# One transformer block on eight cores: round 2's key and value products placed ahead of the first output product

## The chip, the cores and the metric

The kernel runs on the 8 cores of one Trainium2 chip. Every core runs the same program on one sample of the batch of 8 and shares nothing with the others but the chip's memory. The metric is the device time in microseconds (us) of the slowest core. A core has a matrix engine (PE in the profile), a vector engine (DVE), a scalar engine (ACT), GpSimd (POOL), and SyncE (SP), which here only issues transfers. Each engine works through its own list of instructions in the order in which they are written, and waits on semaphores for the others.

## What is computed

The reference, cut to what matters here. Each core takes one of the 8 samples: x is 4096 x 1024 in float32.

```python
mod = (silu(c) @ wmod).reshape(8, 6, 1, -1)
sa, ca, ga, sb, cb, gb = (mod[:, k] for k in range(6))
ga = (2 * (ga >= 0) - 1) * maximum(abs(ga), 0.25)
gb = (2 * (gb >= 0) - 1) * maximum(abs(gb), 0.25)

h = layernorm(x) * (1 + ca) + sa
# 16 heads of 64, a cumulative sum over the 4096 rows
cross, diag, extra = cexp(h @ k1 + p1), cexp(h @ k2), cexp(h @ k3)
values = h @ value_weight
num = cumsum(cross * values) * cexp(p2) * extra + values * diag
den = cumsum(cross) * cexp(p2) * extra + diag
x = x + ga * ((num / den) @ output_weight)

h = layernorm(x) * (1 + cb) + sb
# light feed-forward on all rows, heavy one on the 1024 rows that a router picks
x = x + gb * ffn(h)
```

## The kernel before

All programs are written out by hand, one for each engine, with the order of the lines as the only schedule. The 4096 rows are 32 chunks of 128 rows. Phase one is a loop over `c`, here called round c, which takes chunk c through the attention part. The second phase is the feed-forward part, and the change doesn't touch it.

In round c the matrix engine does, in this order: `key_proj(c)` (key products of chunk c, into the bank `pTOT`), `val_proj(c, 0, 4)` (first half of the value products, into `pVA` and `pVB`), `key_sums(c)` (cumulative sums of the gates), `carry_on(c - 1)` (completes the running sum with the previous chunk), `val_proj(c, 4, 8)`, `heads_turn(c - 1)` (turns the weighted heads of chunk c - 1, into `pX` and `pCR`), `turn(c + 1)` (turns the next normalized chunk, into `pT`), `cumulate(c)` (into `pCA` and `pCB`), and `out_project(c - 1)` (16 products with the output weights `OWb`: 8 into `pX`, then 8 into `pCR`).

The vector engine does in round c: `gates(c)` (four small operations on the key products), `residual_b(c - 2)` (adds `pCR` to the second half of a chunk of x), the `shares_...` steps (denominators and their inverse, with the statistics of a later chunk in between), `second_mean(c - 2)`, `weighted(c)` (`cvt`), `own_part(c)` and `past_part(c)` (the tiles `t2` and `t1`, both in `big`), statistics, and `residual_a(c - 1)` (adds `pX` to the first half). The scalar engine does `exps(c)` on the gates, `normed(c + 1)` (the tile `hbf`), `heads_out(c - 1)` (`pX` and `pCR` into `outT`, printed as `ob`), and `turned(c + 1)` (`pT` into `hT`).

The output weights have to be multiplied with the gain `ga` before their first use. `out_gain` forms the gain from a product done in round 1, and `out_fold(blocks)` multiplies blocks of `OWb` by it, 128 x 1024 values each, 8 blocks in all. It raises the semaphore `folded` once for each block. `out_project(0)` waits for block j before its product j:

```python
if half == 0 and c == 0:
    e.wait_ge(S["folded"], j + 1)
```

`pX` and `pCR` are used by turns for the turned heads and for the output product, so `heads_turn(c)` with c above 0 waits until `residual_a(c - 1)` and `residual_b(c - 1)` have read them (semaphores `xh_a` and `xh_b`). `val_proj(c, 0, 4)` waits for `own_part(c - 1)` (`t2`), and `key_sums(c)` waits for the exponentials of `gates(c)`. `residual_a(c)` waits for `o_a`, `residual_b(c)` for `o_b`, which `out_project(c)` raises at the end of its first and of its second half. From round 3 to 8 the matrix engine ends a round with `mod_rows`, products with other columns of `wmod`, which are loaded while the rounds run.

Of the kernel before, what the change touches and what calls it, by code (L numbers as in the profile page):

```python
# [17 lines left out]
NCH = 32  # L18
# [791 lines left out]
def dve_program(e, T, S, nc):  # L810
# [106 lines left out]
    def out_fold(blocks):  # L917
        for s in blocks:
            w = T["OWb"][:, s * 1024:(s + 1) * 1024]
            e.wait_ge(S[f"ow{s // 2}"], 16)  # L920
            e.scalar_tensor_tensor(w, w, 2.0, T["v_GAb"], ALU.mult, ALU.mult).then_inc(S["folded"], 1)  # L921
# [79 lines left out]
    def shares_close(c):  # L1001
        e.wait_ge(S["den_s"], 4 * c + 4)
        if c > 0:
            e.wait_ge(S["t1"], c)
            e.wait_ge(S["t2"], c)
        e.tensor_tensor(T["ab"].rearrange("p (k h) -> p k h", k=2), T["dw"].rearrange("p (k h) -> p k h", k=2),
                        T["rd"].unsqueeze(1).to_broadcast([128, 2, 16]), ALU.mult).then_inc(S["ab"], 1)
# [41 lines left out]
    for c in range(NCH):  # L1049
        ahead = STATS_AT[c][0] if STATS_AT[c] else None  # L1050
        gates(c)
        if c >= 2:
            residual_b(c - 2)
        if PRE_AT < c <= PRE_AT + NPRE:
            second_shift(c - PRE_AT - 1)
        shares_open(c)
        if ahead is not None:
            first_half(ahead, 0)
        shares_past(c)
        if ahead is not None:  # L1060
            first_half(ahead, 1)
        shares_own(c)
        if c >= 2:
            second_mean(c - 2)
        for n in SQUARES_AT[c]:
            first_mean(n)
        if ahead is not None:
            first_merge(ahead)
        shares_inverse(c)
        if c == MOD_AT + 2:  # L1070
            scale_row()
        shares_close(c)
        if c == 3:
            first_shift(RSTD_AT[c])
        weighted(c)
        if c == 1:
            out_gain()
            out_fold(range(0, 2))
        own_part(c)
        past_part(c)  # L1080
        if c == 1:
            out_fold(range(2, 8))
        for n in STATS_AT[c][1:]:
            first_stats(n)
        if c in RSTD_AT and c > 3:
            first_shift(RSTD_AT[c])
        if PRE_AT <= c < PRE_AT + NPRE:
            second_scale(c - PRE_AT)
        for n in SCORE_AT[c]:
            score(n)  # L1090
        if c >= 1:
            residual_a(c - 1)
        if c == MOD_AT + 4:
            shift_row()
        if c in (MOD_AT + 5, MOD_AT + 6):
            gain_row(c - MOD_AT - 5)
# [85 lines left out]
def pe_program(e, T, S):  # L1182
# [49 lines left out]
    def val_proj(c, lo, hi):  # L1232
        if lo == 0 and c > 0:
            e.wait_ge(S["t2"], c)
        for j in range(lo, hi):
            e.matmul(T["pVA"], T["hT"][:, j * 128:(j + 1) * 128],  # L1236
                     T["WVb"][:, j * 1024: j * 1024 + 512], start=(j == 0), stop=(j == 7))
            m = e.matmul(T["pVB"], T["hT"][:, j * 128:(j + 1) * 128],  # L1238
                         T["WVb"][:, j * 1024 + 512: (j + 1) * 1024], start=(j == 0), stop=(j == 7))
        if hi == 8:  # L1240
            m.then_inc(S["vals"], 1)
# [31 lines left out]
    def out_project(c):  # L1273
        for half, (bank, done) in enumerate((("pX", "o_a"), ("pCR", "o_b"))):
            for j in range(8):
                if half == 0 and (j == 0 or j >= 4):
                    e.wait_ge(S["oTe"], 8 * c + max(4, j + 1))
                if half == 0 and c == 0:
                    e.wait_ge(S["folded"], j + 1)
                m = e.matmul(T[bank], T["outT"][:, j * 128:(j + 1) * 128],  # L1280
                             T["OWb"][:, j * 1024 + half * 512: j * 1024 + half * 512 + 512],
                             start=(j == 0), stop=(j == 7))
            m.then_inc(S[done], 1)
# [22 lines left out]
    for c in range(NCH):  # L1306
        key_proj(c)
        val_proj(c, 0, 4)
        key_sums(c)
        if c > 0:  # L1310
            carry_on(c - 1)
        val_proj(c, 4, 8)
        if c == 1:
            e.wait_ge(S["wga"], 64)
            for half in range(2):
                mod_rows("ga", half, T["pX"] if half == 0 else T["pCR"]).then_inc(S["ga_mm"], 1)
            e.wait_ge(S["ga_ev"], 2)
        if c > 0:
            heads_turn(c - 1)
        if c + 1 < NCH:  # L1320
            turn(c + 1)
        cumulate(c)
        if c > 0:
            out_project(c - 1)
        if MOD_AT <= c < MOD_AT + 6:
            k = c - MOD_AT
            name = ("cb", "sb", "gb")[k // 2]
            e.wait_ge(S["w" + name], 64)
            e.wait_ge(S["hTe"], c + 2)
            mod_rows(name, k % 2, T["pT"].bitcast(F32)).then_inc(S["mod_mm"], 1)  # L1330
# [189 lines left out]
```

## Time and profile before

| | us |
|---|---|
| median of 3 runs | 881.9 (880.14 to 929.98) |
| the profiled execution, device time | 884.11 |
| span of its slowest core (core 7) | 882.5 |
| spans of the other cores | 877.5 to 882.2 |
| PE busy | 751.0 |
| DVE busy | 504.4 |
| ACT busy | 418.0 |

The profile is one execution, taken on every core. The span runs from a core's first instruction to its last. The device time of that execution is 1.6 us above the span of its slowest core. The median comes from other executions. The views below are of core 7 unless a group says otherwise, and all times in them count from the start of that core's span.

### The profile page before, as it was taken

The numbers are of one execution on the slowest core, as the hardware profiler recorded it, in microseconds if no ns is written. First come the engines' busy times: TensorE is split into PE (matmuls) and PEld (weight loads), VectorE is DVE, ScalarE is ACT, GpSimd is POOL, SyncE is SP. The second block draws the span as 40 slices with busy tenths as digits, with TensorE's granted clock in tenths as the row PEclk, the third lists the DMA queues.
The fourth block names the chain that finished last, engine by engine and source line by source line (L and its number), as shares of the span: only waits on it lengthen the run. The fifth ranks groups of instructions, "written<-read, shape, count | busy, mean of one in ns | idle before, by whom it ended". The sixth has DMA issues, their size and how long they took to land.

```text
span 882.5 us, 15333 instructions; the slowest of 8 cores (877.5 to 882.5 us)
## 1 busy us (share of the span) xinstructions
PE 751.0 (85%) x4674; PEld 370.3 (42%) x4674; DVE 504.4 (57%) x1362; ACT 418.0 (47%) x802; POOL 82.6 (9%) x136
## 2 busy tenths in 40 slices
PE   0745788999999999999578787679999999999995
PEld 0722344544555555454233333224444444444442
DVE  3326777888778879999968998886510201000010
ACT  1123265877878876776655666455034200233000
POOL 7021000000000000000101111111220001000001
PEclk9999799999999999999879999899999999999998
DMA  8999996247100000000513699883999312200113
GB/s 163 169 161 166 240 237 168 97 140 98 30 1 1 2 1 14 25 25 26 179 36 137 130 228 230 194 183 154 204 201 162 91 25 38 34 1 1 25 24 48
DMA packets 37617, 90.20 MB, mean 102 GB/s; under 512 B 5409, under 2 KB 5665, under 8 KB 37538
## 3 DMA queue, kind: packets, MB, share of 16 engines
q0 software_dynamic: 21216, 44.31, 33.0%
q1 hardware_dynamic: 16130, 44.90, 14.5%
q8 instruction: 40, 0.66, 0.3%
q14 instruction: 39, 0.32, 0.1%
q10 hardware_dynamic: 192, 0.02, 0.0%
HBM read 95.75 MB, written 31.46 MB: 144 GB/s over the span
## 4 chain that ended last, share of the span: by engine, by line
PE 54%; DVE 20%; issue 15%; DMA 5%; ACT 2%; POOL 1%; DVEq 1%; ACTq 0%; another core or an unknown queue 0%; POOLq 0%
PE pX L1417 6%; PE pCR L1417 6%; DMA WVb<-WV 5%; PE pVA L1236 4%; PE pCR L1280 4%; PE pVB L1238 4%; PE pX L1280 4%; PE pCA L1432 3%; PE pVA L1432 3%; PE pCB L1433 3%; PE pVB L1433 3%; DVE cvt L1014 2%; DVE cvt L1015 1%; PE pX L1354 1%; DVE big L978 1%
## 5 line engine op out<-in xcount | busy, mean ns | idle before, releaser
L1236 PE MATMUL pVA<-WVb,hT 128*128 128x512 bf16 x256 | 98.5, 385 | 0.3 <-DVE big L1023 0.3
L1238 PE MATMUL pVB<-WVb,hT 128*128 128x512 bf16 x256 | 98.0, 383 | 0.0
L1280 PE MATMUL pX<-OWb,ob 128*128 128x512 bf16 x256 | 63.0, 384 | 9.6 <-DVE OWb L921 8.0
L1173 DVE TENSOR_TENSOR h<-pVA,Rb 128x512 f32<-128x512 f32 x4 | 2.8, 692 | 109.0 <-PE pVB L1435 109.0
L1280 PE MATMUL pCR<-OWb,ob 128*128 128x512 bf16 x256 | 62.2, 387 | 0.0
L1417 PE MATMUL pX<-OWb,x 128*128 128x512 bf16 x256 | 60.5, 379 | 0.0
L1417 PE MATMUL pCR<-OWb,x 128*128 128x512 bf16 x256 | 60.5, 379 | 0.0
L660 ACT ACTIVATE WVb<-pX,hcol 128x512 bf16<-128x512 f32 x16 | 11.0, 687 | 90.1 <-PE pX L1417 90.1
L531 ACT ACTIVATE ob<-pX,bvF 128x128 bf16<-128x128 f32 x128 | 36.4, 367 | 24.7 <-PE pX L1264 24.7
L1280 PEld LDWEIGHTS pX<-OWb,ob 128*128 128x128 bf16 x256 | 24.8, 97 | 42.8 <-issue 13.9
L623 ACT COPY OWb<-pT 128x1024 bf16<-128x1024 bf16 x32 | 32.3, 1010 | 20.7 <-PE pT L1342 17.9
L487 ACT ACTIVATE hbf<-x,nb,rs 128x1024 bf16<-128x1024 f32 x32 | 39.7, 1239 | 3.9 <-DVE nb L876 3.7
L978 DVE SCALAR_TENSOR_TENSOR big<-x,nm,Rb 128x1024 bf16<-128x1024 f32 x32 | 40.9, 1278 | 0.7 <-DVE nm L960 0.4
L382 POOL TENSOR_SCALAR n2g<-n2c 128x1 f32<-128x1 f32 x32 | 7.0, 218 | 360.6 <-ACT big L546 207.1
L1280 PEld LDWEIGHTS pCR<-OWb,ob 128*128 128x128 bf16 x256 | 25.4, 99 | 31.2 <-issue 2.0
L1417 PEld LDWEIGHTS pX<-OWb,x 128*128 128x128 bf16 x256 | 24.9, 98 | 30.6 <-issue 0.9
L1417 PEld LDWEIGHTS pCR<-OWb,x 128*128 128x128 bf16 x256 | 25.0, 98 | 30.2
L531 ACT ACTIVATE ob<-pCR,bvF 128x128 bf16<-128x128 f32 x128 | 37.1, 397 | 0.0
L1236 PEld LDWEIGHTS pVA<-WVb,hT 128*128 128x128 bf16 x256 | 25.1, 98 | 28.4 <-issue 1.4
L1123 DVE TENSOR_TENSOR OWb<-pT,hcol 128x1024 bf16<-128x1024 bf16 x4 | 4.9, 1220 | 55.5 <-PE pT L1379 55.5
L1238 PEld LDWEIGHTS pVB<-WVb,hT 128*128 128x128 bf16 x256 | 25.2, 98 | 26.8 <-issue 0.8
L494 ACT COPY hT<-pT 128x1024 bf16<-128x1024 bf16 x32 | 33.9, 1058 | 5.1 <-PE pT L1220 5.1
(337 smaller groups left out, 1800.3 us busy)
## 6 DMA issues: line engine op xcount, KB each, us to landing
x<-x_in SPq DMA_DIRECT2D x32, 512.0 KB, 12.3
y<-x SPq DMA_DIRECT2D x32, 512.0 KB, 8.7
x<-hw POOLq DMA_DIRECT2D x8, 2048.0 KB, 26.4
x<-wmod POOLq DMA_DIRECT2D x24, 512.0 KB, 49.0
d_h<-ob SPq DMA_DIRECT2D x20, 256.0 KB, 2.4
WVb<-WV POOLq DMA_DIRECT2D x4, 512.0 KB, 44.2
OWb<-OW POOLq DMA_DIRECT2D x4, 512.0 KB, 68.2
d_lw<-lw POOLq DMA_DIRECT2D x2, 1024.0 KB, 17.3
```

Source lines behind the costliest of these rows:

```text
L487: e.activation(T["hbf"], xrow(T, c), AF.Identity, bias=T["nb1"][:, c:c + 1], scale=T["rs1"][:, c:c + 1]).then_inc(S["hn"], 1)
L494: e.copy(T["hT"], T["pT"]).then_inc(S["hTe"], 1)
L531: e.activation(T["outT"][:, b * 128:(b + 1) * 128], bank[:, (b % 4) * 128:(b % 4 + 1) * 128], AF.Identity, bias=T["bvF"][:, b:b + 1]).then ...
L623: e.copy(T["hTg"][g % 2].rearrange("p (k n) -> p k n", k=8)[:, :, t * 128:(t + 1) * 128], T["pT"].rearrange("p (k n) -> p k n", k=8)).then ...
L978: e.scalar_tensor_tensor(T["jkD"], xrow(T, c), T["nm"][:, c:c + 1], T["Rb"], ALU.add, ALU.mult, accum_out=T["s_sb"][:, c:c + 1]).then_inc( ...
L1014: e.tensor_tensor(heads(T["cvA"], 8), heads(T["pVA"], 8), per_head(T["crbf"][:, 0:8], 8), ALU.mult)
L1236: e.matmul(T["pVA"], T["hT"][:, j * 128:(j + 1) * 128], T["WVb"][:, j * 1024: j * 1024 + 512], start=(j == 0), stop=(j == 7))
L1238: m = e.matmul(T["pVB"], T["hT"][:, j * 128:(j + 1) * 128], T["WVb"][:, j * 1024 + 512: (j + 1) * 1024], start=(j == 0), stop=(j == 7))
L1280: m = e.matmul(T[bank], T["outT"][:, j * 128:(j + 1) * 128], T["OWb"][:, j * 1024 + half * 512: j * 1024 + half * 512 + 512], start=(j == ...
L1417: m = e.matmul(T["w1ps"][b % 2], T["v_hw1b"][:, at: at + 128], T["hTg"][j][:, s * 512:(s + 1) * 512], start=(s == 0), stop=(s == 7))
L1432: e.matmul(pa, lhs, T["v_hw2b"][:, b * 1024: b * 1024 + 512], start=(b == 0), stop=False)
L1433: e.matmul(pb, lhs, T["v_hw2b"][:, b * 1024 + 512:(b + 1) * 1024], start=(b == 0), stop=False)
```

## The change

The matrix engine keeps `out_project(0)` back: it leaves the end of round 1 and goes behind `val_proj(2, 4, 8)`, so that the key and value products of chunk 2 come first. `turn(3)` goes right behind it, ahead of `heads_turn(1)`. The vector engine does blocks 2 and 3 of the fold behind `past_part(1)`, then `gates(2)`, and then blocks 4 to 7. `residual_a(0)`, `residual_b(0)` and `second_mean(0)` stand together in round 2, between `shares_close(2)` and `weighted(2)`. The scalar engine's and GpSimd's lists are the same, and so are the transfers of SyncE.

```diff
@@ vector engine
         gates(c)
-        if c >= 2:
+        if c == 2:
+            out_fold(range(4, 8))
+        if c > 2:
             residual_b(c - 2)
...
         shares_own(c)
-        if c >= 2:
+        if c > 2:
             second_mean(c - 2)
...
         shares_close(c)
+        if c == 2:
+            residual_a(0)
+            residual_b(0)
+            second_mean(0)
         if c == 3:
             first_shift(RSTD_AT[c])
         weighted(c)
...
         if c == 1:
-            out_fold(range(2, 8))
+            out_fold(range(2, 4))
...
-        if c >= 1:
+        if c >= 2:
             residual_a(c - 1)
@@ matrix engine
         val_proj(c, 4, 8)
+        if c == 2:
+            out_project(0)
+            turn(3)
...
             heads_turn(c - 1)
-        if c + 1 < NCH:
+        if c + 1 < NCH and c != 2:
             turn(c + 1)
         cumulate(c)
-        if c > 0:
+        if c > 1:
             out_project(c - 1)
```

On the matrix engine, the first place is the seam of rounds 1 and 2. `pT` is written by the turn of chunk 2, `pCA` and `pCB` by `cumulate(1)`, `pTOT` by `key_proj(2)`. Before:

```order
L1220 MATMUL pT<-idb,hbf 128x128 x8
L1270 MATMUL pCA<-cvt,Ub 128x512
L1271 MATMUL pCB<-cvt,Ub 128x512
L1280 MATMUL pX<-OWb,ob 128x512 x8
L1280 MATMUL pCR<-OWb,ob 128x512 x8
L1227 MATMUL pTOT<-K123f,hT 128x48 x8
L1229 MATMUL pTOT<-kbrow,ones1b 128x48
L1236 MATMUL pVA<-WVb,hT 128x512
```

The same seam now, where the row `x8` of `key_proj(2)` follows `cumulate(1)` at once:

```order
L1226 MATMUL pT<-idb,hbf 128x128 x8
L1276 MATMUL pCA<-cvt,Ub 128x512
L1277 MATMUL pCB<-cvt,Ub 128x512
L1233 MATMUL pTOT<-K123f,hT 128x48 x8
L1235 MATMUL pTOT<-kbrow,ones1b 128x48
L1242 MATMUL pVA<-WVb,hT 128x512
L1244 MATMUL pVB<-WVb,hT 128x512
```

The sixteen rows of the output product have left this place. They now stand between the last two value products of round 2 and the heads of chunk 1, with the turn of chunk 3 behind them:

```order
L1242 MATMUL pVA<-WVb,hT 128x512
L1244 MATMUL pVB<-WVb,hT 128x512
L1286 MATMUL pX<-OWb,ob 128x512 x8
L1286 MATMUL pCR<-OWb,ob 128x512 x8
L1226 MATMUL pT<-idb,hbf 128x128 x8
L1269 MATMUL pX<-idb,big 128x128
L1270 MATMUL pX<-idb,big 128x128
```

Behind the value products came the heads at once, before the change; now both banks are first filled and must be read once more.

On the vector engine, the place is from `past_part(1)` (L1029) to `shares_own(2)`. L921 is a fold of one block, L966 to L972 are `gates(2)`, L948 and L954 the two halves of the residual. Before:

```order
L1029 TENSOR_TENSOR big<-pCB,ab 128x512
L921 SCALAR_TENSOR_TENSOR OWb<-OWb,x 128x1024 x6
L948 SCALAR_TENSOR_TENSOR x,sm<-pX,x 128x512
L966 TENSOR_TENSOR kk<-pTOT,p1s 128x16
L968 TENSOR_SCALAR kk<-pTOT 128x32
L970 TENSOR_SCALAR kk<-kk 128x16
L972 TENSOR_TENSOR kk<-kk,p2s 128x16
L954 SCALAR_TENSOR_TENSOR x,sm<-pCR,x 128x512
L985 TENSOR_TENSOR dc<-pTOT,run 128x16
```

Now:

```order
L1029 TENSOR_TENSOR big<-pCB,ab 128x512
L921 SCALAR_TENSOR_TENSOR OWb<-OWb,x 128x1024 x2
L966 TENSOR_TENSOR kk<-pTOT,p1s 128x16
L968 TENSOR_SCALAR kk<-pTOT 128x32
L970 TENSOR_SCALAR kk<-kk 128x16
L972 TENSOR_TENSOR kk<-kk,p2s 128x16
L921 SCALAR_TENSOR_TENSOR OWb<-OWb,x 128x1024 x4
L985 TENSOR_TENSOR dc<-pTOT,run 128x16
```

The gates have moved ahead of four of the folds, and both halves of the residual have left this stretch. They come back behind the shares (L1006), ahead of the weighted values (L1014):

```order
L999 RECIPROCAL rd<-dc 128x16
L1006 TENSOR_TENSOR ab<-dw,rd 128x32
L948 SCALAR_TENSOR_TENSOR x,sm<-pX,x 128x512
L954 SCALAR_TENSOR_TENSOR x,sm<-pCR,x 128x512
L960 TENSOR_SCALAR nm<-sm 128x1
L1014 TENSOR_TENSOR cvt<-pVA,crbf 128x512
```

So `weighted(2)` now stands behind the whole residual of chunk 0.

## Rows read from the trace of the kernel before

**Rows 1.** The page, costliest groups: busy and mean, idle before, and its releaser.

```profile
L1280 PE MATMUL pX<-OWb,ob 128*128 128x512 bf16 x256 | 63.0, 384 | 9.6 <-DVE OWb L921 8.0
```

**Rows 2.** Timeline of PE, rounds 1 and 2: start, us, instruction, idle before and releaser.

```profile
85.07 0.38 PE L1280 MATMUL pX<-OWb,ob 128*128 128x512 bf16 x1 [1.57 <-DVE OWb L921]
...
95.79 3.62 PE L1280 MATMUL pCR<-OWb,ob 128*128 128x512 bf16 x8
99.20 0.46 PE L1227 MATMUL pTOT<-K123f,hT 128*128 128x48 bf16 x8
...
101.46 0.17 PE L1251 MATMUL pTOT<-crbf,Ub 128*128 128x16 bf16 x1
```

**Rows 3.** Timeline of DVE, from the folds to the shares of round 2.

```profile
86.58 0.68 DVE L1023 TENSOR_TENSOR big<-pVB,ab 128x512 bf16<-128x512 f32 x1
...
88.37 6.89 DVE L921 SCALAR_TENSOR_TENSOR OWb<-OWb,x 128x1024 bf16<-128x1024 bf16 x6
96.10 0.69 DVE L948 SCALAR_TENSOR_TENSOR x<-pX,x 128x512 f32<-128x512 f32 x1 [0.84 <-PE pX L1280]
...
99.90 0.18 DVE L966 TENSOR_TENSOR kk<-pTOT,p1s 128x16 f32<-128x16 f32 x1 [3.10 <-PE pTOT L1229]
...
100.61 0.69 DVE L954 SCALAR_TENSOR_TENSOR x<-pCR,x 128x512 f32<-128x512 f32 x1
```

**Rows 4.** Timeline of DVE, from the shares of round 2 to round 3.

```profile
101.86 0.17 DVE L985 TENSOR_TENSOR dc<-pTOT,run 128x16 f32<-128x16 f32 x1 [0.55 <-PE pTOT L1253]
...
104.38 0.69 DVE L1014 TENSOR_TENSOR cvt<-pVA,crbf 128x512 bf16<-128x512 f32 x1
...
110.29 0.18 DVE L966 TENSOR_TENSOR kk<-pTOT,p1s 128x16 f32<-128x16 f32 x1
```

**Rows 5.** Timeline of ACT: turned chunk 2, and the exponentials of round 2.

```profile
84.28 1.06 ACT L494 COPY hT<-pT 128x1024 bf16<-128x1024 bf16 x1
100.78 0.22 ACT L501 ACTIVATE crbf<-kk 128x16 bf16<-128x16 f32 x1 [15.44 <-DVE kk L970]
```

**Rows 6.** Timeline of PE, end of round 2, and start of round 3's last product.

```profile
105.81 0.38 PE L1270 MATMUL pCA<-cvt,Ub 128*128 128x512 bf16 x1 [0.62 <-DVE cvt L1015]
...
107.97 1.89 PE L1280 MATMUL pCR<-OWb,ob 128*128 128x512 bf16 x8
109.70 0.36 PE L1227 MATMUL pTOT<-K123f,hT 128*128 128x48 bf16 x8
...
122.06 1.89 PE L1208 MATMUL pT<-x 128*128 128x512 bf16 x8
```

**Rows 7.** Window of the folds: us, busy of PE, PEld, DVE, ACT, POOL, granted clock, DMA.

```profile
84.00:99.40 15.40, 7.87 (x21) 2.22 (x22) 11.96 (x14) 1.34 (x3) 0.00 (x0) 0.56 1.06 229
```

**Rows 8.** Timeline of PE on core 0: output products of rounds 1 and 3.

```profile
90.86 2.80 PE L1280 MATMUL pCR<-OWb,ob 128*128 128x512 bf16 x8
...
112.80 3.24 PE L1280 MATMUL pX<-OWb,ob 128*128 128x512 bf16 x8 [1.01 <-ACT ob L531]
```

**Rows 9.** SyncE's load behind its wait for the `cb` columns: core 7, core 0.

```profile
115.77 2.36 SPq L271 DMA_DIRECT2D x<-x_in  x3
114.57 1.69 SPq L271 DMA_DIRECT2D x<-x_in  x3
```

**Rows 10.** Two of the cores: span and mean granted clock.

```profile
core 5: 877.5 us, clock 0.972
...
core 7: 882.5 us, clock 0.970
```

**Rows 11.** PE, key products of rounds 3 and 31: core 5, then core 7.

```profile
105.56 0.19 PE L1229 MATMUL pTOT<-kbrow,ones1b 1*128 1x48 bf16 x1
410.07 0.19 PE L1229 MATMUL pTOT<-kbrow,ones1b 1*128 1x48 bf16 x1
...
109.99 0.19 PE L1229 MATMUL pTOT<-kbrow,ones1b 1*128 1x48 bf16 x1
414.64 0.19 PE L1229 MATMUL pTOT<-kbrow,ones1b 1*128 1x48 bf16 x1
```

## The prediction

> **What bounds the kernel now.** I read the page's costliest groups first. The output products (L1280) take 63.0 us in one bank alone, and behind their idle time of 9.6 us stands one releaser above all: the folds, L921, with 8.0 us [rows 1]. All 8 waits lie in one place, the first output product, so I read that place in the timelines of the matrix and the vector engine.
>
> On the matrix engine, `out_project(0)` starts at 85.07, and its second half at 95.79 [rows 2]. In between it runs 8 products, one for each block that the vector engine releases. The second half then takes 3.62 us where the same 8 products take 1.89 us in round 2 [rows 2, 6]. The reason is in the window of the folds: granted clock 0.56 on average, so mostly the lower of the two levels, 1.2 GHz and not 2.4 [rows 7]. `key_proj(2)` starts only at 99.20.
>
> On the vector engine, six folds in a row take 6.89 us, 1.15 us each. Then it stands idle 0.84 us for the first half and 3.10 us for the key products of chunk 2, which are queued behind the output product [rows 3]. It gets a further 0.55 us of idle time before the shares [rows 4]. So for about 10 us the matrix engine waits for the vector engine, and then the vector engine waits for the matrix engine. Neither is the bound of the whole stretch; the order is.
>
> Whether time won here reaches the end is to be read from the cores, since they pass this place at different times. The key products of round 3 come at 105.56 on core 5 and 109.99 on core 7, a difference of 4.43 us. In round 31 it is 4.57 us [rows 11], and in the spans 5.0 us [rows 10]. An earlier start of round 3 is thus carried on nearly one for one. The stretch behind is bound by its own chain and not by arrivals at fixed times.
>
> **The change, part by part.** I follow core 7, the slowest.
>
> Folds and gates. `past_part(1)` ends and the folds begin at 88.37 [rows 3]. Two blocks: 88.37 + 2 x 1.15 = 90.7. `gates(2)` takes 100.61 - 99.90 = 0.7 us, to 91.4. Four folds take 4.6 us, to 96.0. The gates' cost to the last four folds, 0.7 us, is free if the matrix engine is not yet at block 5 when it is due. That is so here: below, it reaches the output product only after 94.
>
> Key and value products. `hT` of chunk 2 is ready at 84.28 + 1.06 = 85.3 [rows 5], so `key_proj(2)` runs from there, and `gates(2)` at 90.7 finds it done. `val_proj(2, 0, 4)` must wait for `own_part(1)` (`t2`), which ends at 86.58 + 0.68 = 87.3 [rows 3]. Its 8 products take 1.7 us at the upper clock, or 3.4 us at the lower. Either way they end by 90.7. This first half is hidden wholly under folds.
>
> A new wait. `key_sums(2)` needs the exponentials of `gates(2)`. In the old round, the exponential came 100.78 + 0.22 - 99.90 = 1.1 us behind the start of the gates, and the key sums 101.46 - 99.90 = 1.56 us behind it, held by value products too [rows 2, 3, 5]. These are the two bounds. I take the middle, since the first is without the handover to the matrix engine and the second has the value products in it: 90.7 + 1.3 = 92.0. The matrix engine idles up to 1.3 us here, and behind this wait are queued the carry, the second half of the value products, and the output product. Those who wait for these are `weighted(2)` and the residual, which come after 98 on the vector engine.
>
> Clock. From 92.0 the matrix engine has dense work. How soon does the clock rise? On core 7 the second half of `out_project(0)` ran dense from 95.79 and all 8 of its products ran at the low clock, (99.20 - 95.79) / 8 = 0.43 us each; on core 0 the same 8 took only 2.80 us [rows 2, 8], so the clock rose inside them. I take both ends. Low clock until 96: carry and value products are 10 products, 4.3 us, to 96.3. High clock from 92: 10 x 0.22 = 2.2 us, to 94.2.
>
> Output product. In the low case all folds are done at 96.3, and the 16 products take 2 x 1.73 us at the upper clock [rows 6], to 99.8, visible to the waiting engine at about 100.0. In the high case it starts at 94.2, waits for the last block at 96.0, ends its first half at 96.4 and its second at 98.2. The 8 waits that cost 8.0 us thus shrink to less than one. What is late next is the vector engine.
>
> Vector engine. From the shares to the weighted values it took 104.38 - 101.86 = 2.5 us [rows 4]. That stretch starts at 96.0 now and ends at 98.5, with the key sums long there. Then come both residual halves, 0.7 us each [rows 3], to 99.9, and the mean, which waits for the result just written. A small operation takes 0.17 to 0.18 us (L985, L966), so I bound it by that and by twice that. High case: `weighted(2)` at 100.1 instead of 104.38 [rows 4], a gain of 4.3 us. Low case: the second residual half waits for 100.0, ends at 100.7, and `weighted(2)` starts at 101.0, a gain of 3.4 us. Here the residual stands in front of `weighted(2)`, a new wait on the vector engine; all of round 2's parts and `cumulate(2)` are queued behind it.
>
> The turns. `turn(3)` needs `hbf`, for which the scalar engine has the time from the exponentials at 92 to the end of the output product; it was idle for 15.44 us around this place [rows 5]. `heads_turn(1)` needs the residual's reads, at 99.2 and at the latest 100.7, and so stands ahead of `cumulate(2)`, which comes 1.4 us behind the start of the weighted values (105.81 - 104.38). That is the order and about the spacing of the old round, where the heads went over into `outT` in that time. From `cumulate(2)` to `key_proj(3)` it was 3.9 us [rows 6], and from the weighted values to `gates(3)` 5.9 us of unbroken work [rows 4]. Both move as they are.
>
> The rest of the kernel has the same operations in the same order, and costs nothing new. The total work of each engine is unchanged; only idle time goes.
>
> **Sum.** The gain lies between 3.4 and 4.3 us, and I take 3.8 us. Against the profiled execution that is 884.1 - 3.8 = 880.3 us. That execution stands 2.2 us above the median of 881.9 us, whose runs I am to forecast, so 881.9 - 3.8 = **878.1 us**.
>
> **A page on the clock.** The rows show that single products with waits between them, 8.0 us in total, came with the lower level [rows 1, 7]. The Trainium skill, TensorE: Matmul & The Clock Gate (section "HAM oscillation — how this bites in real kernels"), says that groups of matmuls with waits between them can fall back to the half-rate clock each time, and pay for it in each group. It speaks against this change, which puts a wait of 2 us before the value products of chunk 2, one of about 1.3 us between their halves, and one for the residual before the turned heads. The third rival below is this rule at work.
>
> **Rivals.** First: a low-clock stretch appears in a later round of the slowest core. On core 0, the first half of round 3's output product took 3.24 us where 1.89 is usual [rows 8], though its order is that of core 7. Where such a stretch falls differs by core, and the change moves everything by 4 us. It costs 3.24 - 1.89 = 1.4 us: 878.1 + 1.4 = 879.5. For it speaks that the time is the maximum over eight cores; against it, that the runs before drew the same lots. Chance 0.22.
>
> Second: nothing is gained. If the clock stays low until the end of `out_project(0)`, the 16 products take 6.8 us from 96.3, to 103.2; the second residual half ends at 103.9, the mean at 104.3, and `weighted(2)` starts where it did. The same comes out if the gates or the key sums are held by something that I don't see. Time 881.9. Against it speaks core 0, with its 2.80 us. Chance 0.12.
>
> Third, and on the other side: the clock stays low beyond that, because the turned heads wait for the residual and the matrix engine idles again. Then `out_project(1)` also runs at the lower level: from `cumulate(2)` at 105.8, 0.9 us and 6.8 us, to 113.5 and not 109.7. That is 3.8 us lost, 885.7 us. It decides from the point where the clock has not risen before 103. This is what the page's rule would do here. Dense work from 92.0 to about 100 speaks against it. Chance 0.05.
>
> Fourth: fixed arrivals take the gain back. The columns for round 3's last product were there when SyncE's load behind that wait was issued, at 115.77 on core 7, and used at 122.06 [rows 6, 9]. Moved by 3.8 us that leaves 2.5 us. On core 0, ahead by 5 us, they came at 114.57 [rows 9], so there part of the gain would be lost, but that core isn't the slowest. Price at most 2 us on the set: 880. Chance 0.04.
>
> **How the numbers follow.** Forecast 0.57. The range has the larger gain, 4.3 us, and the spread between the median and the fastest run, 1.8 us, at its lower end: 881.9 - 6.1 = 875.8. The upper end takes in the case without a gain: 882.3. Left out is the slower rival and what I don't see. All cases are within 2% of 881.9 (17.6 us), which is about what a measurement of this kernel can tell from no change: 0.98 for that, 0.01 on each side.
>
> **What would show it.** In the profile after: the folds as releaser of the output product near 1 us or gone; key products of chunk 2 at about 85 us; a wait of about 1 us before the key sums; the vector engine without a gap over 1 us from the folds to the weighted values, which start at 100 to 101; key products of round 3 at about 106 on core 7, 4 us earlier than before relative to round 1. Wrong would be: a granted clock of 0.50 beyond 97 us, an idle time before `weighted(2)`, or a gain in round 3 that is gone by round 10.

## The result, and the profile after

The changed kernel takes 880.35 us (median of 20 runs, 876.41 to 895.66), the kernel before 882.7 us (20 runs). The ratio of the two is 0.9967, with a 95% interval of 0.9953 to 0.998: it is faster by 2.9 us, between 1.8 and 4.1, a third of a percent. A few runs, in which some cores of one half of the chip took longer at a lower clock, are left out of all ratios and mean spans here. The forecast was 878.1 us, 3.8 us less than 881.9. The profiled execution took 878.99 us and has spans of 871.1 to 877.4 us, where the one before has 877.5 to 882.5.

The page's group that answers to [rows 1], now of core 0, the slowest, shows the folds gone as a releaser. What is left are two waits for the scalar engine, 1.0 us in round 3 and 0.6 us in round 31:

```profile
L1286 PE MATMUL pX<-OWb,ob 128*128 128x512 bf16 x256 | 60.4, 379 | 1.6 <-ACT ob L531 1.6
```

The timeline of the matrix engine on core 7, from `cumulate(1)` to the start of round 3, answers to [rows 2] and [rows 6]:

```profile
79.86 0.38 PE L1277 MATMUL pCB<-cvt,Ub 128*128 128x512 bf16 x1
82.34 0.43 PE L1233 MATMUL pTOT<-K123f,hT 128*128 128x48 bf16 x8 [2.10 <-ACT hT L494]
...
84.14 0.59 PE L1242 MATMUL pVA<-WVb,hT 128*128 128x512 bf16 x1 [1.22 <-DVE big L1023]
84.51 0.63 PE L1244 MATMUL pVB<-WVb,hT 128*128 128x512 bf16 x1
...
88.49 0.17 PE L1257 MATMUL pTOT<-crbf,Ub 128*128 128x16 bf16 x1 [0.79 <-ACT crbf L501]
...
92.77 1.89 PE L1286 MATMUL pX<-OWb,ob 128*128 128x512 bf16 x8
94.49 1.89 PE L1286 MATMUL pCR<-OWb,ob 128*128 128x512 bf16 x8
96.22 0.61 PE L1226 MATMUL pT<-idb,hbf 128*128 128x128 bf16 x8
...
98.97 0.38 PE L1276 MATMUL pCA<-cvt,Ub 128*128 128x512 bf16 x1 [1.03 <-DVE cvt L1015]
...
102.85 0.36 PE L1233 MATMUL pTOT<-K123f,hT 128*128 128x48 bf16 x8
103.15 0.19 PE L1235 MATMUL pTOT<-kbrow,ones1b 1*128 1x48 bf16 x1
```

The 8 waits for folds are gone. In their place stand three waits: 2.10 us for `hT`, 1.22 us for `own_part(1)`, 0.79 us for the exponentials. Both halves of the output product run at the upper clock, 1.89 us each, where the second took 3.62 us in [rows 2]. The clock is low in the value products instead (0.63 us in the record, 0.43 us from start to start).

The timeline of the vector engine on core 7 answers to [rows 3] and [rows 4]:

```profile
79.57 0.69 DVE L909 SCALAR_TENSOR_TENSOR x<-x 128x512 f32<-128x512 f32 x1
...
85.10 2.35 DVE L921 SCALAR_TENSOR_TENSOR OWb<-OWb,x 128x1024 bf16<-128x1024 bf16 x2
87.37 0.17 DVE L966 TENSOR_TENSOR kk<-pTOT,p1s 128x16 f32<-128x16 f32 x1
...
87.86 4.63 DVE L921 SCALAR_TENSOR_TENSOR OWb<-OWb,x 128x1024 bf16<-128x1024 bf16 x4
92.40 0.17 DVE L985 TENSOR_TENSOR dc<-pTOT,run 128x16 f32<-128x16 f32 x1
...
94.76 0.69 DVE L948 SCALAR_TENSOR_TENSOR x<-pX,x 128x512 f32<-128x512 f32 x1
...
96.49 0.69 DVE L954 SCALAR_TENSOR_TENSOR x<-pCR,x 128x512 f32<-128x512 f32 x1 [1.03 <-PE pCR L1286]
...
97.54 0.69 DVE L1014 TENSOR_TENSOR cvt<-pVA,crbf 128x512 bf16<-128x512 f32 x1
```

The idle times of 0.84, 3.10 and 0.55 us of [rows 3] and [rows 4] are gone; one of 1.03 us has come, for the second half of the output product.

The granted clock is read from the windows of core 7 (us, busy of PE, PEld, DVE, ACT, POOL, clock, DMA), which answer to [rows 7]:

```profile
84.00:89.00 5.00, 4.08 (x13) 1.31 (x13) 4.99 (x10) 0.98 (x3) 0.00 (x0) 0.50 1.05 245
89.00:92.00 3.00, 3.00 (x9) 1.04 (x8) 3.00 (x4) 0.55 (x1) 0.00 (x0) 0.50 1.05 256
92.00:96.00 4.00, 4.00 (x18) 1.75 (x17) 3.19 (x12) 0.00 (x0) 0.00 (x0) 0.91 1.01 231
```

**A measure for the place.** The spans of core 7 differ by 6.0 us between the two executions, but 3.3 us of that lie ahead of the folds: before, the product for the gain waited 2.26 us for its columns of `wmod`, and such arrivals differ from one execution to the next (in `no_folds` below, whose instructions are the same up to here, the same operation came at 77.53 us). So I count from the start of the last gain operation (L909, the first row above) to the last key product of round 3 (L1229 before, L1235 after), and call this the stretch. The two rows of the kernel before, from the matrix and the vector engine of core 7:

```profile
76.92 1.89 PE L1208 MATMUL pX<-x 128*128 128x512 bf16 x8 [2.26 <-DMA x<-wmod]
...
82.83 0.69 DVE L909 SCALAR_TENSOR_TENSOR x<-x 128x512 f32<-128x512 f32 x1
```

On core 7 the stretch was 109.99 - 82.83 = 27.16 us and is 103.15 - 79.57 = 23.58 us. From the same rows of all cores:

```
core                     0     1     2     3     4     5     6     7   median
stretch, before      26.28 26.62 27.10 26.70 27.66 26.47 26.96 27.16    26.8
stretch, after       23.11 23.80 22.45 23.27 23.15 22.43 22.44 23.58    23.1
round 3, before      15.77 14.09 14.09 14.09 14.09 14.09 14.09 14.09
round 3, after       14.09 14.08 14.08 14.09 14.08 15.78 15.78 14.09
round 5, before      15.73 14.16 14.17 14.17 15.71 14.17 14.16 14.17
round 5, after       14.53 15.49 14.17 14.16 14.17 15.64 15.78 14.17
```

The stretch is 3.7 us shorter. Not all of this is the order of the work. In the kernel before, the stretch grows with the time that the second half of the output product took: 26.28 us on core 0 with 2.80 us, 26.62 on core 1 with 3.14, 26.96 on core 6 with 3.48, 27.10 on core 2 with 3.62. Only core 4 lies above this line, by 0.6 us. Carried on to 1.89 us the line gives 25.4 us. So, by this estimate, about 1.4 of the 3.7 us come from the clock in these 8 products, and the rest from the order. All other rounds to the 12th agree within 0.2 us between the two kernels and among the cores, as do rounds 12 to 31 together (195.4 us in both). Rounds 3 and 5 do not: on some cores they are up to 1.7 us longer, before on two cores, after on four (on core 0 by 0.4 us only).

### The profile page after: what moved, and what is told of

It reads as the page before. It is cut to its first block, busy times and chain, and to the rows that moved or that the text cites. A ratio compares the mean times of both kernels' runs of the same rounds, so it can differ in the third digit from the quotient of the medians.

```text
span 877.4 us, 15333 instructions; the slowest of 8 cores (871.1 to 877.4 us)
## 1 busy us (share of the span) xinstructions
PE 754.3 (86%) x4674; PEld 371.8 (42%) x4674; DVE 504.5 (57%) x1362; ACT 418.0 (48%) x802; POOL 82.5 (9%) x136
## 4 chain that ended last, share of the span: by engine, by line
PE 55%; DVE 19%; issue 15%; DMA 5%; ACT 2%; POOL 1%; DVEq 1%; ACTq 0%; POOLq 0%
PE pX L1426 6%; PE pCR L1426 6%; DMA WVb<-WV 5%; PE pVA L1242 4%; PE pVB L1244 4%; PE pX L1286 4%; PE pCR L1286 4%; PE pCA L1441 3%; PE pVA L1441 3%; PE pVB L1442 3%; PE pCB L1442 3%; DVE cvt L1014 2%; PE pX L1363 2%; DVE cvt L1015 1%; DVE big L978 1%
## 5 line engine op out<-in xcount | busy, mean ns | idle before, releaser
L1286 PE MATMUL pX<-OWb,ob 128*128 128x512 bf16 x256 | 60.4, 379 | 1.6 <-ACT ob L531 1.6
L1363 PE MATMUL pX<-OWb,WVb 128*128 128x512 bf16 x128 | 35.5, 427 | 1.4 <-ACT OWb L623 1.4
## 6 DMA issues: line engine op xcount, KB each, us to landing
x<-hw POOLq DMA_DIRECT2D x8, 2048.0 KB, 25.4
```

The source lines that it names most:

```text
L1286: m = e.matmul(T[bank], T["outT"][:, j * 128:(j + 1) * 128], T["OWb"][:, j * 1024 + half * 512: j * 1024 + half * 512 + 512], start=(j == ...
L1363: m = e.matmul(T["w1ps"][b % 2], T["v_lw1b"][:, j * 512 + b * 128: j * 512 + (b + 1) * 128], T["hTg"][g % 2][:, j * 512:(j + 1) * 512], st ...
```

## Experiments

Each kernel ran beside the kernel before on the same chip. The ratio is that of its times to those of the kernel before. The stretch and the time of rounds 3 to 31 are medians of the 8 cores in one profiled execution. The mean span is that of all cores over all runs of the ratio, with that of the kernel before beside it.

```
kernel            ratio (95% interval)        stretch  rounds 3-31  mean span (before)
before            1                            26.8     304.7
changed           0.9967 (0.9953 to 0.9980)    23.1     304.8       874.6
gates_late        1.0025 (1.0007 to 1.0043)    28.5     306.0       879.7 (877.9)
gates_first       0.9972 (0.9954 to 0.9989)    22.4     306.2       874.7 (877.9)
weighted_first    0.9982 (0.9964 to 1.0001)    22.4     306.0       875.1 (877.9)
filled            0.9997 (0.9983 to 1.0012)    22.4     306.1       875.0 (877.9)
turn_back         0.9962 (0.9943 to 0.9982)    23.2     304.9       874.7 (877.9)
no_folds          0.9994 (0.9976 to 1.0012)    23.1     304.5       876.3 (877.9)
late_pauses       0.9967 (0.9948 to 0.9986)    23.3     303.0       874.6 (877.9)
all_moves         0.9969 (0.9950 to 0.9987)    22.4     305.6       874.3 (877.9)
pauses_loads      0.9954 (0.9939 to 0.9969)    23.1     302.0       873.5 (878.1)
all_loads         0.9934 (0.9922 to 0.9946)    22.4     302.0       871.9 (878.1)
```

**gates_late: one part undone.**

```diff
@@ of the changed kernel
         gates(c)
-        if c == 2:
-            out_fold(range(4, 8))
...
         if c == 1:
-            out_fold(range(2, 4))
+            out_fold(range(2, 8))
```

> The changed kernel, but gates(2) stand behind all six remaining folds, as before the change. The measure is the stretch from the start of the last gain operation (L909) to the last key product of round 3, as the median of 8 cores: 26.8 us before the change, 23.1 us after it. My theory: the place of the gates carries the change, since key_sums(2), the second half of the value products and the output product are all queued behind the exponentials. Then the key sums come 4.6 us later, the products behind them partly at the low clock, and the stretch is 27 to 28 us; the time is that of the kernel before or up to 1 us more. Rival: it is enough that the output product stands behind the value products, whatever the gates do; then the stretch stays at 23.1 to 23.8 us.

The stretch is 28.5 us, 1.7 us more than before the change. On core 0 the matrix engine waits for the gates like this:

```profile
92.35 0.17 PE L1255 MATMUL pTOT<-crbf,Ub 128*128 128x16 bf16 x1 [5.83 <-DVE kk L972]
```

With all else of the change in place and only the gates behind the folds, the kernel is slower than before, by 2.2 us (0.6 to 3.8). So the change pays only with the place of the gates, and the rival falls. The loss was above what I expected (27 to 28 us of stretch, and up to 1 us of time); on core 0 the products behind this wait ran at the low clock up to the first half of the output product.

**gates_first, weighted_first, filled: what is left in round 2.**

```diff
@@ gates_first: no fold between past_part(1) and gates(2)
         if c == 2:
-            out_fold(range(4, 8))
+            out_fold(range(2, 8))
...
         if c == 1:
-            out_fold(range(2, 4))
@@ weighted_first
             residual_a(0)
-            residual_b(0)
-            second_mean(0)
         weighted(c)
+        if c == 2:
+            residual_b(0)
+            second_mean(0)
@@ filled: filler(n) is n products of WVb, 512 wide, into pX
+        if c == 2:
+            e.wait_ge(S["oTe"], 8)
+            filler(4)
         key_proj(c)
+        if c == 2:
+            filler(6)
         val_proj(c, 0, 4)
+        if c == 2:
+            filler(10)
         key_sums(c)
```

> The changed kernel, but gates(2) stand ahead of all six remaining folds (none between past_part(1) and the gates). The wait of 0.8 us before the key sums goes, the second half of the value products follows the first, and the output product is held by the last fold alone. Theory (the vector engine's 1.0 us wait for the second half of the output product is the last idle time on the path): the stretch falls by about 1 us, from 23.1 to 22.1 us. Rival (the vector engine's work is the bound already): 23.1 us.

> The changed kernel, but weighted(2) stands between residual_a(0) and residual_b(0), so the vector engine no longer waits idle for the second half of the output product. Theory: weighted(2) starts 2 us earlier, cumulate(2) about 1 us earlier, as it stands behind the turned heads, and the stretch falls from 23.1 to 22.2 us. Rival: own_part(2), which needs the turned heads and so the second residual, comes later by the same amount, round 3's gates are held by it, and the stretch stays at 23.1 us or rises.

> The changed kernel with 20 products more on the matrix engine (4 ahead of key_proj(2), 6 behind it, 10 ahead of key_sums(2)), whose result in pX is overwritten, so that it has work in its waits. The question is what the low clock costs in the changed kernel. If work in the waits keeps the clock up, value products of chunk 2 take 0.22 us each and not 0.43, the second half ends 1.7 us earlier, the output product is held by the last fold and ends 1.6 us earlier, and the stretch falls by about 1 us, to 22.0 us. If the low clock isn't on the path because the folds hold the output product anyway, it stays at 23.1 us. If the clock falls in spite of the filling, the ten products ahead of the key sums run at 0.43 us each and the stretch grows by up to 3 us.

All three come out at the same 22.4 us of stretch, near what I expected of each (22.0 to 22.2 us), with 22.43 to 22.45 us on most of their cores (on all eight in `filled`). Cores 2, 5 and 6 of the changed kernel have it too. On core 0 of `filled` the vector engine is idle for at most 0.24 us at a time from the gain to `cumulate(2)`. So 22.4 us is the vector engine's own work up to there, plus 4.2 us from there to the last key product, and the changed kernel is 0 to 1.4 us above it, by how the clock falls. In `filled` on core 0 the clock never fell (the same columns as above):

```profile
80.00:84.00 4.00, 4.00 (x26) 1.85 (x26) 4.00 (x7) 0.00 (x0) 0.00 (x0) 1.00 1.07 218
84.00:88.00 4.00, 3.65 (x20) 1.55 (x18) 4.00 (x8) 1.53 (x3) 0.00 (x0) 1.00 1.06 237
```

Yet none of the three is faster than the changed kernel, and `filled` is no faster than the kernel before. The missing time lies behind the stretch. Rounds 3 to 31 took 306.1 to 306.3 us in the mean of their cores, against 305.2 us before the change and 305.6 us in the changed kernel, and it is rounds 3 and 5 again. One reason is the low clock, as below. The other shows on core 7 of `filled`, whose round 3 took 16.8 us, in the timeline of the matrix engine at its end:

```profile
108.76 1.89 PE L1290 MATMUL pCR<-OWb,ob 128*128 128x512 bf16 x8
113.18 1.89 PE L1214 MATMUL pT<-x 128*128 128x512 bf16 x8 [2.53 <-DMA x<-wmod]
```

The columns of `wmod` for the last product of the round arrive after it is due. `filled` also has the widest spread: its slowest core is on average 4.3 us above the mean of its cores, that of the changed kernel 3.3 us, of the kernel before 2.6 us. Its mean span is within 0.4 us of the changed kernel's, so it is mostly this spread that takes its gain away. Where it comes from was not tried.

**turn_back: another part undone.** `turn(3)` stands behind `heads_turn(1)` again.

> The changed kernel with turn(3) back behind heads_turn(1). turn(3) takes 0.45 us on the matrix engine and fills a wait in either place (the wait for the residual ahead of the turned heads, or the 1 us wait for the weighted values behind them), so the stretch stays at 22.4 to 23.8 us, median 23.1, and the time is that of the changed kernel, 3 us below the kernel before. Rival: the turn belongs to the gain, since the turned chunk is copied late by the scalar engine; then the stretch grows by 0.5 us or more.

The stretch is 23.2 us and the ratio 0.9962, the changed kernel's within the intervals, as expected. This part of the change does nothing that can be measured.

**no_folds: the cost taken away.** The eight folds are left out of the kernel before, so the gain isn't applied. The waits for the output weights stay, and the matrix engine gets such waits of its own.

```diff
-            e.scalar_tensor_tensor(w, w, 2.0, T["v_GAb"], ALU.mult, ALU.mult).then_inc(S["folded"], 1)
+            if s in (0, 7):
+                e.engine_nop().then_inc(S["folded"], 4)
```

> The kernel before with the eight folds left out: the output weights are used without the gain, so 9.2 us of vector engine work and the waits for it are gone. It bounds what this place can give, and asks whether more than 4 us would be carried to the end. The output product would start right behind cumulate(1), at the high clock, and the stretch falls from 26.8 to about 16 us. If time won here is carried one for one, the cores' spans fall by 10 to 11 us. If arrivals hold it (the columns for round 3's last product, at about 115 us), round 3 grows from 14.1 to 18 us or more and the spans fall by 5 to 7 us.

I was wrong in both branches. The stretch falls by 3.7 us only, not by 11. On core 7 the output product now waits for the weights themselves:

```profile
83.93 1.87 PE L1282 MATMUL pX<-OWb,ob 128*128 128x512 bf16 x4 [4.16 <-DVEq L922]
85.59 3.62 PE L1282 MATMUL pCR<-OWb,ob 128*128 128x512 bf16 x8
```

The releaser is the vector engine's queue, which from the end of `past_part(1)` at 81.1 us does nothing but wait for the last blocks of `OW`, until 83.9. On the other seven cores this wait of the matrix engine takes 4.9 to 5.9 us. So the arrival of the output weights was a second limit, right behind the folds, and the old order of the matrix engine meets it even without a single fold. The changed order reaches its output product after that arrival. Of the 3.7 us, only about 1.5 us are seen in the mean span. In the profiled execution the second phase took 473.2 us on cores 0 and 5 and 467.2 to 467.8 us on most others. Whether the other values of x have a part in this is open, since kernels with the right values show such times too (last section).

**late_pauses and all_moves: the clock in rounds 3 and 5.** The matrix engine waits 1.4 and 1.0 us in round 3 and 2.7 us in round 5, here called pauses. Two small pieces of the vector engine stand ahead of the work that it waits for: `first_shift(1)`, for the normalization of later chunks, and `scale_row()`, for the router's row of constants. Each is moved, on top of the changed kernel (`late_pauses`) and on top of `gates_first` (`all_moves`).

```diff
         shares_open(c)
+        if c == 3:
+            first_shift(RSTD_AT[c])
...
-        if c == MOD_AT + 2:
-            scale_row()
         shares_close(c)
-        if c == 3:
-            first_shift(RSTD_AT[c])
...
         past_part(c)
+        if c == MOD_AT + 2:
+            scale_row()
```

> The changed kernel with two moves more on the vector engine: first_shift(1) of round 3 stands behind shares_open(3), not behind shares_close(3), and scale_row() of round 5 stands behind past_part(5), not ahead of shares_close(5). These take away the matrix engine's waits of 1.4, 1.0 and 2.7 us in rounds 3 and 5. My theory of why part of what the moves save in round 2 is missing at the end: low-clock stretches of 1.4 to 2.7 us follow these waits on some cores and not on others, and nowhere else before round 31. Then, from the key products of round 3 to those of round 31, every core takes the same time within 0.3 us, about 302 us (2.5 us less than the 304.6 us of a core without such a stretch), and the time is 5 to 7 us below the kernel before. Rival: the low clock comes by itself at such times whatever the waits are; then round 3 or 5 still is 1.4 us or more longer on some cores. Second rival: the columns for round 3's last product arrive at about 114 us and hold round 3 where it is; then round 3 takes 13 to 14 us still.

> The same two moves on top of the kernel whose gates(2) stand ahead of all six remaining folds. If both theories hold, the stretch to round 3 is 22.4 us on nearly all cores, rounds 3 to 31 take 302 us on all, and the time is 6 to 8 us below the kernel before. If the arrivals of round 3's columns hold it, it is no faster than the kernel with the late pauses taken out alone.

First, what these rounds look like in the changed kernel on core 5, one of the slow ones (timeline of the matrix engine):

```profile
106.72 0.61 PE L1226 MATMUL pT<-idb,hbf 128*128 128x128 bf16 x8 [1.42 <-ACT hbf L487]
108.77 3.42 PE L1286 MATMUL pX<-OWb,ob 128*128 128x512 bf16 x8 [1.01 <-ACT ob L531]
111.98 2.09 PE L1286 MATMUL pCR<-OWb,ob 128*128 128x512 bf16 x8
...
136.66 0.59 PE L1276 MATMUL pCA<-cvt,Ub 128*128 128x512 bf16 x1 [2.67 <-DVE cvt L1015]
137.47 2.99 PE L1286 MATMUL pX<-OWb,ob 128*128 128x512 bf16 x8
```

On core 7 the same waits are followed by products of 1.89 us:

```profile
109.72 0.61 PE L1226 MATMUL pT<-idb,hbf 128*128 128x128 bf16 x8 [1.42 <-ACT hbf L487]
...
111.77 1.89 PE L1286 MATMUL pX<-OWb,ob 128*128 128x512 bf16 x8 [1.01 <-ACT ob L531]
```

With the pauses gone, every group of output products of rounds 3 and 5 took 1.89 us, on all eight cores. The same holds for all four kernels without the pauses, 64 such rounds. In the eight kernels with them, the output products ran in part at the low clock in 34 of 128. So the stretches at the low clock did hang on the waits. But the rounds differ still, from 12.3 to 13.6 us and from 12.3 to 15.3 us, for another reason. The matrix engine on core 7 of `late_pauses`, at the ends of both rounds:

```profile
112.89 1.89 PE L1214 MATMUL pT<-x 128*128 128x512 bf16 x8 [0.83 <-DMA x<-wmod]
...
140.64 1.89 PE L1214 MATMUL pT<-x 128*128 128x512 bf16 x8 [2.97 <-DMA x<-wmod]
```

It is the columns of `wmod` again, awaited on five cores in round 3 and on seven in round 5. In `all_moves`, earlier still, rounds 3 and 5 take 12.8 to 14.4 and 14.0 to 16.9 us, and it is no faster than the changed kernel. Both my first theory and the second rival were right, each for a part, but the times that I forecast were missed: 5 to 8 us below the kernel before, where 2.9 and 2.7 us were measured. For `late_pauses` part of this stays open: its rounds 3 to 31 are 1.8 us shorter than the changed kernel's, its mean span the same. Its profiled execution, at 876.64 us, was the fastest of its twelve, so it may show fewer waits than the others had.

**pauses_loads and all_loads: the arrivals.** SyncE issues loads that nobody needs yet behind the arrival of the columns.

```diff
-    e.dma_start(T["rtb"], T["rtok"]).then_inc(S["rt_lg"], 16)
-    for c in range(11, 14):
-        load_x(c)
     e.wait_ge(S["wcb"], 64)
+    load_x(11)
+    load_x(12)
+    e.dma_start(T["rtb"], T["rtok"]).then_inc(S["rt_lg"], 16)
+    load_x(13)
+    e.wait_ge(S["wsb"], 64)
     for c in range(14, NEARLY):
         load_x(c)
```

> The kernel with the pauses of rounds 3 and 5 taken out, and SyncE's loads of x chunks 11 to 13 and of the routing row issued behind the arrival of round 3's columns, those of chunks 14 to 16 behind that of round 5's columns. In the kernel without the pauses, the matrix engine waited 0.7 to 1.2 us for the columns in round 3 on most cores and up to 3.0 us in round 5. Theory: these columns share the transfer engines with 2 MB of x and of the routing row that nobody needs yet; with those issued later the columns come earlier, round 3 takes 12.3 us and round 5 12.3 to 12.6 us on all cores, rounds 3 to 31 take 302 us, and the mean of the cores' spans falls by 1 to 1.5 us more. Rival: the columns' own queue sets their pace, so they come no earlier and the waits stay; or the late chunks are now awaited, and round 4 or 6 grows by 1 us or more.

> The same later loads, on the kernel with the gates ahead of all six folds and without the pauses. There the arrivals cost most: round 3 took 12.8 to 14.4 us and round 5 14.0 to 16.9 us. If the loads were in the way, both fall to about 12.3 us, the stretch stays at 22.4 us, and this is the fastest of all, the mean of the spans 5.5 to 6.5 us below the kernel before. If the columns' own queue sets their pace, it is no faster than the kernel without the later loads (3.6 us below).

In `pauses_loads`, round 3 takes 12.3 us (12.4 on core 2) and round 5 12.2 us on every core; round 6 has grown from 11.8 to 13.1 or 13.2 us, since it now bears the vector engine's work that round 5 had. The late loads are not the cause: in `late_pauses`, without them, round 6 took 13.1 us too on the one core whose round 5 was 12.3 us. The mean of the spans is 1.1 us below that of `late_pauses`, as expected, though the intervals of the two ratios overlap. Rounds 3 to 31 take 301.9 to 302.4 us on all eight. This is core 0 of `all_loads` in rounds 3 and 5, where the waits for `wmod` were:

```profile
109.54 1.89 PE L1286 MATMUL pCR<-OWb,ob 128*128 128x512 bf16 x8
111.27 1.89 PE L1214 MATMUL pT<-x 128*128 128x512 bf16 x8
...
134.17 1.89 PE L1286 MATMUL pCR<-OWb,ob 128*128 128x512 bf16 x8
135.89 1.89 PE L1214 MATMUL pT<-x 128*128 128x512 bf16 x8
```

There is no wait in either. Round 3 takes 12.3 us on five cores; on cores 2, 3 and 6 there still is a wait for `wmod`, of 0.3 to 1.6 us. Core 2 comes to it earliest, but core 1, ahead of 3 and 6, has none. Round 5 takes 12.2 us on all. `all_loads` takes 875.63 us, against 881.67 us of the kernel before beside it: ratio 0.9934 (0.9922 to 0.9946), 5.8 us less. It beats both kernels, the changed one clearly by its interval, and the mean of its spans lies 6.2 us below the kernel before, within the 5.5 to 6.5 us that I expected. Against `all_moves` only the loads differ, and the ratio falls from 0.9969 to 0.9934, so the waits for the columns did cost time. Against `pauses_loads` only the gates and folds differ. The mean spans are 1.6 us apart (873.5 and 871.9), but the stretch accounts for only 0.7 us of that. In the profiled executions the second phase differs as well (471.0 and 468.8 us in the mean of the cores), with the same work. So what the place of the gates gives here isn't shown beyond 0.7 us.

## Why the prediction was right, and where it was off

**The bound.** Right: the order of the two engines was the bound of this place, and the idle times of both went as described. About 1.4 us of the gain, by the estimate above, is the low clock that came with the old order. What I didn't see is the arrival of the output weights directly behind it (`no_folds`). It didn't touch the sum, since the new order passes the place later.

**Folds and gates.** Right. The change's two folds took 2.35 us and four took 4.63 us, and the last block was done before the output product reached it. `gates_late` shows that the change loses time without this part.

**The new wait.** 1.3 us taken for the time from the gates to the key sums, measured 88.49 - 87.37 = 1.1 us, the lower of my two bounds; the wait itself was 0.79 us.

**Clock.** The low case was core 7's: the clock stayed low through the second half of the value products, and rose at their end. In the terms of the stretch, my two ends on core 7 are 27.2 less 4.3 and less 3.4, 22.9 and 23.8 us. Core 7 took 23.6 us, and all cores 22.4 to 23.8 us, so the better end was set 0.5 us too high. Against the median, `filled`, without any low clock, gives 26.8 - 22.4 = 4.4 us of gain.

**Vector engine.** The wait for the second half was there, 1.03 us, and `weighted(2)` came 3.6 us earlier relative to the gain: (104.38 - 82.83) - (97.54 - 79.57) = 3.6. I had written that no gap over 1 us would be left; in the low case of my own sum there is one of about 1 us, so this mark contradicted it.

**Sum.** 3.8 us for this place, measured 3.7 us. The time fell by 2.9 us, and the measured 880.35 us lie 2.2 us above the forecast of 878.1. Of that, 0.8 us is the kernel before, which took 882.7 us in this measurement and not 881.9. The range held the measured time, but it would have held a change without any gain as well, so that alone says little. The mechanism was right for round 2; the term that was mis-sized is the one that I gave as "the rest of the kernel costs nothing new". What rounds 3 and 5 took beyond 14.09 and 14.17 us adds up to 4.8 us over the eight cores before, and to 8.1 us after: 0.4 us more for each core. I had this as the first rival, with a chance of 0.22 and a price of 1.4 us on the slowest core; it came on three cores of eight, at 1.3 to 1.7 us for one round. That is one execution of each kernel, and such stretches fall differently in each. Over all profiled kernels with the pauses, round 5 had one on 4 of 16 cores where the output product stands in its old place, and on 24 of 48 where it stands in its new one (the kernel before and `no_folds`; the six others). That the change makes them more frequent is suggested by this, and not shown. 3.7 - 0.4 = 3.3 us is also what the mean spans give (877.9 in the experiments' runs of the kernel before, 874.6), though the 0.4 us may be chance. From there to the 2.9 us of the slowest cores it is less than the interval can tell.

**The third rival.** Within round 2, waits of 2.1, 1.2 and 0.8 us came with a granted clock of 0.50 on core 7. On core 0 of `filled`, with work in these waits, it stayed at 1.00. The Trainium skill, TensorE: Matmul & The Clock Gate (section "HAM oscillation — how this bites in real kernels"), says that groups of products with waits between them can each fall back to the lower clock, and the trace agrees up to here. Out to the next output product it didn't come true: the windows of core 7 show 0.91 from 92 to 96 us, and both halves of `out_project(1)` took 1.89 us on all eight cores.

**The second rival**, no gain at all, didn't occur either. **Fixed arrivals** cost the changed kernel 0.4 us on core 0, in round 5, where the matrix engine waited 0.2 us for the columns. My fourth rival looked at round 3's columns alone, and round 5's were the later ones, here and in `late_pauses` and `all_moves`. I had called the stretch behind this place bound by its own chain and not by arrivals, from the differences between cores; that holds only as far as the earliest core of the kernel before goes. Beyond it, in `filled`, `gates_first` and `late_pauses`, arrivals took up to 3 us on single cores, more than the 2 us at most of that rival.

## What to carry to other kernels

When an engine waits for weights that are being prepared, put independent work that is ready in front of the waiting instruction, and check that this work's own small feeder (here the gates, 0.7 us) isn't queued behind the long preparation: moved without it, the same change lost 1.7 us at this place, where it gains 3.7 us with it. Time won in a stage is kept only until the next thing that comes at a fixed time or hangs on a pause, so read the following rounds on every core, count from an event inside the kernel and not from its start, and move the limits of the following rounds together. On top of the changed kernel, the earlier gates and the removed pauses added nothing measurable, singly or together (ratios 0.9972, 0.9967, 0.9969). With the later loads on top of both the ratio became 0.9934, 2.9 us more. The later loads alone were not tried.

## What the runs showed of the hardware

The same waits of 1.4 and 1.0 us in round 3 are followed by products at the upper clock on some cores and by 3.42 us for the next 8 products on others, in one and the same execution. A wait of 2.67 us in round 5 does the same. With these waits shortened to 1.0 us and less, no output product at the low clock was seen in these rounds on any core. The length of a wait alone doesn't decide: of the waits for `wmod` at the ends of rounds 3 and 5, 19 took 1.5 to 3.7 us in all kernels together, and 15 of them were followed by 8 products in 1.89 us, the longest (3.68 us, core 7 of `all_moves`) among them. After the other four, of 2.2 to 3.5 us on other cores of the same execution, the 8 products took 2.4 to 3.5 us.

I hadn't expected the second phase to vary as it does: from the key products of round 31 to the end, the cores took from 467.1 to 474.7 us in the kernels with the right values, with the same work. Core 1 of `pauses_loads` took 473.4 us there at a mean clock of 0.964 over its whole span, core 0 467.8 us at 0.972. That is more than the change is worth, and can decide which core is the slowest. What it comes from was not tried.
